# ScalarE makes the one-hots of a segment sum, VectorE the transposed ones of its picks

## The chip, the cores and the metric

The kernel runs on one core of a Trainium2 chip. The core has TensorE (PE in the profile), VectorE (DVE), ScalarE (ACT), GpSimd (POOL) and SyncE (SP, which here only issues DMAs). The metric is the device time of one execution in microseconds. Before the change it is 2724.81 us, the median of three runs (2723.3 to 2727.12).

## The reference, cut to what matters

A graph layer of 6250 nodes and 206250 edges (sorted by destination), beside an attention-like mixing of the same rows, and then a feed-forward layer of eight experts of which two are chosen for the whole input.

```python
def _L0_gnn_ref(x, edge_index, W, attn_l, attn_r, bias):
    h = (x @ W).reshape(n, HEADS, OUT_C)               # 8 heads of 32
    a1 = jnp.sum(h * attn_l, axis=-1)
    a2 = jnp.sum(h * attn_r, axis=-1)
    src, dst = (edge_index[0], edge_index[1])
    e = a1[src] + a2[dst]
    e = jax.nn.leaky_relu(e, negative_slope=NEG_SLOPE)
    seg_max = jax.ops.segment_max(e, dst, num_segments=n)
    ex = jnp.exp(e - seg_max[dst])
    denom = jax.ops.segment_sum(ex, dst, num_segments=n)
    alpha = ex / denom[dst]
    message = h[src] * alpha[:, :, None]
    out = jax.ops.segment_sum(message, dst, num_segments=n)
    ...
xn = _layernorm(x, axis=-1)
x = x + _L0_gnn_ref(xn, ...) + _L0_mix_ref(xn[None], ...)[0]
x = x + _L0_ffn_ref(_layernorm(x, axis=-1)[None], ...)[0]
```

## The kernel before

The first pass (to about 105 us) normalises the 49 tiles of 128 rows, multiplies them by W and stores a table `h_tab` of 264 columns per node (h and the term a1) in HBM. The last part (from about 2275 us) is the feed-forward layer.

Between them stands the edge loop, which the change touches. Edges go in columns of 128; two columns (G = 2) make a step, which belongs to one tile of 128 destination nodes; four steps (SB = 4), so eight columns (TB = 8), make a batch, and there are 214 batches (NB). Three of each batch's buffers exist (R3 = 3, index q): `ring` (gathered rows), `hot` (one-hots in f32, edges on partitions and nodes along the columns, 128x1024) and `hotT` (the transposed ones in bf16, nodes on partitions and edges along the columns, 128x1024). The loop over batches is written once per engine (`batch`, called by `phases`), each engine runs its own list in the order written, and semaphores tie them together. Per batch b the engines do this:

- GpSimd issues eight indirect DMAs (L582), each of which gathers 128 rows of `h_tab` into one column of `ring[q]`. It waits for the list of indices (`idx_ready`) and, per step, for the sum of batch b-3 that last read the buffer (`summed`).
- SyncE loads the destinations of batch b+3, the same row on all partitions, as bf16 into `hotT[q]` (L463, 256 KB), once the picks of that buffer are done (`a2c_picked`).
- ScalarE waits for the gathers of batch b, copies the indices of batch b+3 (L677), waits for `u_ready` of batch b+1 and makes its exponentials (L690, L691), then turns `hotT` of batch b+2 into one-hots in place: L682 squares (destination minus the partition's number), L684 takes the positive part of one minus that. Behind it stand ScalarE's parts of the side work (below).
- TensorE picks the destination's terms for batch b+1 with `hotT` (L868, it waits for `hotT_ready`), then does the sums of batch b, four steps of two products of `hot` and `ring` (L903).
- VectorE scales the messages (L1319, two halves) with ScalarE's exponentials, adds finished sums into `acc` (L1327, the sums of steps 2 and 3 of the batch before in between), makes `hot` of batch b+2 by one comparison (L1212), adds step 0, then makes the exponents of batch b+1 (`exponents`, L1297 to L1302, after its gathers have landed), and adds step 1.

Side work of the mixing is spread over the batches, three batches to one tile. In the 49 rounds called "qk" TensorE makes q and k in the batch with q = 0 (L910, L912, behind ScalarE's copy L743 of the round before); ScalarE squares them for q = 1 (L720, L721); VectorE scales them for q = 2 (L1364 to L1367); ScalarE squares again (L724, L726) and TensorE multiplies (L921, L923) and turns (L927). All of these ScalarE instructions stand behind the one-hots of their batch.

`pcol` holds minus the partition's number (L1117), `iota_p` the numbers 0 to 127 along the columns, `iota_b` a copy of it in PSUM (L1216), `dstT` the destinations with edges on partitions.

Of the kernel before, what the change touches and what calls it, by code (L numbers as in the profile page):

```python
# [109 lines left out]
def build(nc, x, src, dst, W, attn_l, attn_r, gnn_bias, W_qkv, b_qkv, W_out, b_out,  # L110
# [7 lines left out]
    with ExitStack() as ctx:  # L118
# [3 lines left out]
        def sem(name):  # L122
            return ctx.enter_context(nc.semaphore(name))
# [81 lines left out]
        pk_ex = bank[1][:, 0:TB * H].rearrange("p (j h) -> p j h", h=H)  # L205
        iota_b = bank[1][:, 2 * P:3 * P]
        seg_z = work[:, s1 + TB * P // 2:s1 + 3 * TB * P // 2].rearrange("p (h e) -> p h e", h=H)
# [118 lines left out]
        hotT_ready = sem("hotT_ready")  # L326
        dst_squared = sem("dst_squared")
        a2c_picked = sem("a2c_picked")
# [293 lines left out]
        def _(act):  # L622
# [55 lines left out]

            def transposed(b, q, n):

                act.wait_ge(dst_in[q], n * 16)
                nc.scalar.activation(hotT[q], hotT[q], ACT.Square, bias=pcol[:]).then_inc(dst_squared, 1)  # L682
                act.wait_ge(dst_squared, b + 1)
                nc.scalar.activation(hotT[q], hotT[q], ACT.Relu, bias=ones[:, 0:1], scale=-1.0).then_inc(hotT_ready, 1)  # L684

# [17 lines left out]
            nc.scalar.copy(acc[:, 0:A_COLS], acc[:, A_COLS:2 * A_COLS]).then_inc(acc_zero, 1)  # L703
            transposed(0, 0, 1)
            transposed(1, 1, 1)
            weights(0, 0)

            def batch(i, q, side, first):
                b = i * R3 + q
                last = isinstance(i, int) and i == IT  # L710
                if not last:
                    act.wait_ge(gathered[q], 16 * TB * (i + 1))
                    index(b + R3, q)
                    weights(b + 1, (q + 1) % R3)
                    transposed(b + 2, (q + 2) % R3, i + 1 if q < 1 else i + 2)
                if side == "qk":
# [78 lines left out]
        def _(pe):  # L795
# [95 lines left out]
            def batch(i, q, side, first):  # L891
# [4 lines left out]
                for s in range(SB):  # L896
                    if s % HS == 0:
                        pe.wait_ge(msg_ready, b * 2 + s // HS + 1)
                    if s == 0:
                        pe.wait_ge(den_ready, b + 1)  # L900
                    wait(pe, added, b * SB + s + 1 - len(MB))
                    for g in range(G):
                        ins = mm(bank[MB[(q * SB + s) % len(MB)]][:, 0:TW], hot[q][:, s * G + g, :], ring[q][:, s * G + g, :],  # L903
                                 start=(g == 0), stop=(g == G - 1))
                    ins.then_inc(summed, 1)
# [137 lines left out]
        def _(dve):  # L1043
# [66 lines left out]
            def lows():  # L1110
# [5 lines left out]
                own(v.tensor_copy(ucol, kcol.bitcast(I32)))  # L1116
                v.tensor_scalar(pcol[:], ucol[:, 0:1], -1.0, None, ALU.mult)  # L1117
                v.tensor_scalar(kcol, ucol, 1.0, None, ALU.add)
# [89 lines left out]

            def one_hots(b, q):

                wait(dve, summed, (b - R3 + 1) * SB)
                v.tensor_tensor(hot[q], iota_b.unsqueeze(1).to_broadcast([P, TB, P]),  # L1212
                                dstT[:, bass.ds(b * TB, TB)].unsqueeze(2).to_broadcast([P, TB, P]),
                                ALU.is_equal).then_inc(hot_ready, 1)

            own(v.tensor_copy(iota_b, iota_p[:]))  # L1216
            dve.wait_ge(steps_kept, 2 * KCH)
            dve.wait_ge(dst_stored, 16)
            one_hots(0, 0)
            one_hots(1, 1)  # L1220


# [67 lines left out]
            def exponents(b, q, n):  # L1290
# [11 lines left out]
                v.tensor_scalar(z[0], z[2], 0.0, None, ALU.min).then_inc(u_ready, 1)  # L1302

            exponents(0, 0, 1)

            def batch(i, q, side, first):
# [29 lines left out]
                if not last:  # L1336
                    one_hots(b + 2, (q + 2) % R3)
                if side == "mix" and first and q == 0:
# [198 lines left out]
```

## Time and profile before

| | us |
|---|---|
| median of three runs | 2724.81 |
| the profiled execution, its own time | 2721.37 |
| its span in the trace | 2719.6 |
| busy: PE, DVE, POOL, ACT | 2081.6, 1729.8, 1658.0, 882.6 |
| first gather of the edge loop begins, last one ends | 106.71, 2249.71 |
| mean granted TensorE clock | 0.838 |

The span is what lies between the first and the last instruction of the trace; 1.8 us of the execution's own time lie around it. "Idle before, releaser" names what ended an engine's waiting; "issue" is time in which the engine waited for nothing that the profile shows. A time in the timeline counts from the start of the span.

### The profile page before, as it was taken

How to read it: one execution, taken by the hardware profiler on the slowest of the kernel's cores; microseconds unless marked ns; L12 is line 12 of the kernel's file. 1: busy time of each engine (PE TensorE's matmuls, PEld its weight loads, DVE VectorE, ACT ScalarE, POOL GpSimd, SP SyncE). 2: the span in 40 equal slices, each digit the busy share in tenths (PEclk: the TensorE clock that was granted, in tenths of full speed). 3: DMA queues.
4: the chain of work that ended last, by engine and by line, in shares of the span. 5: the costliest groups of instructions: out<-in, count | busy, mean ns of one | idle time of the engine just before them, and what ended most of it. 6: DMA issues, size and time to landing. Idle time of an engine off the chain costs nothing.

```text
span 2719.6 us, 37147 instructions
## 1 busy us (share of the span) xinstructions
PE 2081.6 (77%) x8328; PEld 1421.3 (52%) x8329; DVE 1729.8 (64%) x3616; ACT 882.6 (32%) x1863; POOL 1658.0 (61%) x1763
## 2 busy tenths in 40 slices
PE   6677777777777777777777777888878763799997
PEld 4454445454445544554545545555555541477776
DVE  6666666666666666666666677677777668233334
ACT  3523333333333333333333332222222222333332
POOL 3377777777777777777777777777777770000000
PEclk9778888878888888778788788888888775899999
DMA  8655555555555555555555555555555550100000
GB/s 279 225 145 149 145 144 153 149 144 145 151 149 145 147 150 147 144 150 152 142 146 150 149 146 159 161 163 161 160 158 162 136 135 16 32 18 17 17 17 25
DMA packets 182607, 359.22 MB, mean 132 GB/s; under 512 B 39571, under 2 KB 92651, under 8 KB 182572
## 3 DMA queue, kind: packets, MB, share of 16 engines
q0 software_dynamic: 82848, 233.35, 32.0%
q1 hardware_dynamic: 98052, 123.87, 15.0%
q10 hardware_dynamic: 1672, 1.59, 0.2%
q8 instruction: 15, 0.25, 0.0%
q14 instruction: 20, 0.16, 0.0%
HBM read 325.91 MB, written 32.75 MB: 132 GB/s over the span
## 4 chain that ended last, share of the span: by engine, by line
PE 37%; DVE 16%; issue 15%; DMA 13%; ACT 11%; POOL 6%; DVEq 1%; ACTq 0%; POOLq 0%; SPq 0%
DMA work<-h_tab,idx 12%; PE bank L903 10%; PE bank L1016 6%; POOL work L582 6%; ACT work L682 5%; PE bank L1006 4%; DVE zs L1297 4%; PE bank L921 3%; PE bank L912 3%; DVE acc L1327 2%; DVE zb L1299 2%; DVE zb L1298 2%; DVE zb L1300 2%; PE bank L815 1%; PE bank L910 1%
## 5 line engine op out<-in xcount | busy, mean ns | idle before, releaser
L582 POOL DMA_INDIRECT work<-h_tab,idx x1712 | 1621.8, 947 | 522.5 <-issue 439.0
L903 PE MATMUL bank<-work 128*128 128x264 f32 x3424 | 1086.2, 469 | 302.5 <-DVE acc L1327 293.4
L903 PEld LDWEIGHTS bank<-work 128*128 128x128 f32 x3424 | 737.2, 230 | 559.9 <-DVE acc L1327 395.1
L1319 DVE TENSOR_TENSOR work<-work,bank 128x1024 f32<-128x1024 f32 x428 | 520.0, 1215 | 167.4 <-issue 149.7
L1327 DVE TENSOR_TENSOR acc<-bank,acc 128x264 f32 x854 | 365.2, 428 | 284.2 <-PE bank L903 279.9
L690 ACT ACTIVATE bank<-zb 128x64 f32<-128x64 f32 x214 | 48.7, 228 | 1453.4 <-DVE zb L1302 1453.4
L1212 DVE TENSOR_TENSOR work<-bank,cols 128x1024 f32<-128x1024 f32 x215 | 260.4, 1212 | 0.0
L684 ACT ACTIVATE work<-work,ones 128x1024 bf16<-128x1024 bf16 x215 | 246.8, 1148 | 7.0
L682 ACT ACTIVATE work<-work,pcol 128x1024 bf16<-128x1024 bf16 x215 | 243.5, 1132 | 9.0 <-DMA work<-dst_d 9.0
L609 POOL COPY work<-acc 128x768 f32 (+2 forms) x17 | 13.6, 803 | 369.4 <-PE bank L968 296.2
L1297 DVE TENSOR_REDUCE zs<-bank 128x128 f32<-128x384 f32 x214 | 118.0, 552 | 161.0 <-DMA work<-h_tab,idx 160.5
L1006 PE MATMUL bank<-work 128*128 128x384 f32 (+1 forms) x544 | 177.4, 480 | 13.9 <-DMA work<-L_ffn_b 7.7
L868 PEld LDWEIGHTS bank<-a2p,work 128*128 128x128 bf16 x1712 | 95.8, 108 | 168.1 <-issue 158.2
L868 PE MATMUL bank<-a2p,work 128*128 x1712 | 103.6, 199 | 84.5 <-ACT work L684 71.5
L921 PE MATMUL bank<-xn_c,k 128*128 128x257 f32 (+1 forms) x196 | 106.6, 643 | 80.4 <-ACT sq L726 80.4
L1006 PEld LDWEIGHTS bank<-work 128*128 128x128 f32 x544 | 100.6, 192 | 84.7 <-ACT work L777 8.5
L912 PE MATMUL bank<-wqkv,xnt_c 128*128 128x512 f32 x196 | 125.9, 777 | 0.0
L1483 DVE TENSOR_TENSOR wqkv<-bank,acc 128x256 f32<-128x256 f32 x49 | 20.8, 424 | 160.3 <-PE bank L1016 160.3
L910 PE MATMUL bank<-bqk,ones 1*128 1x512 f32 x98 | 54.2, 632 | 66.3 <-ACT q2t_c L743 66.3
L921 PEld LDWEIGHTS bank<-xn_c,k 128*128 128x128 f32 (+1 forms) x196 | 45.8, 289 | 107.2 <-ACT sq L726 103.5
L1016 PE MATMUL bank<-work 128*128 128x256 f32 x400 | 87.8, 379 | 0.0
L1016 PE MATMUL bank<-work,cols 128*128 128x256 f32 x384 | 84.2, 379 | 0.0
(236 smaller groups left out, 1878.4 us busy)
## 6 DMA issues: line engine op xcount, KB each, us to landing
work<-dst_d SPq DMA_DIRECT2D x216, 256.0 KB, 3.8
work<-h_tab,idx POOLq DMA_INDIRECT x1712
xx_d<-acc SPq DMA_DIRECT2D x49, 256.0 KB, 3.4
xnt_c<-xx_d SPq DMA_DIRECT2D x66, 128.0 KB, 3.7
h_tab<-acc SPq DMA_DIRECT2D x49, 132.0 KB, 2.9
xn_c<-xx_d SPq DMA_DIRECT2D x49, 128.0 KB, 2.3
q2t_d<-q2t_c SPq DMA_DIRECT2D x49, 128.0 KB, 1.9
out<-wqkv SPq DMA_DIRECT2D x16, 384.0 KB, 2.5
```

The costliest lines, as they stand in the source:

```text
L582: nc.gpsimd.indirect_dma_start(out=ring[q][:, j, :], out_offset=None, in_=h_tab, in_offset=bass.IndirectOffsetOnAxis(ap=idx[:, q, j:j + 1] ...
L682: nc.scalar.activation(hotT[q], hotT[q], ACT.Square, bias=pcol[:]).then_inc(dst_squared, 1)
L684: nc.scalar.activation(hotT[q], hotT[q], ACT.Relu, bias=ones[:, 0:1], scale=-1.0).then_inc(hotT_ready, 1)
L903: ins = mm(bank[MB[(q * SB + s) % len(MB)]][:, 0:TW], hot[q][:, s * G + g, :], ring[q][:, s * G + g, :], start=(g == 0), stop=(g == G - 1))
L912: ins = mm(bank[5][:], xnt_c[:, k, :], wqkv[:, k, 0:2 * C], start=False, stop=(k == KC - 1))
L921: mm(bank[6 + k][:, 0:C + 1], k2[0:n, k * P:(k + 1) * P], xn_c[0:n, :], start=begin, stop=end, skip_group_check=True)
L1006: ins = mm(bank[HB[f]][:, 0:n * P], w1_sb[:, f // FC, k, (f % FC) * P:(f % FC + 1) * P], x2t[p][:, k, 0:n * P], start=(k == 0), stop=(k == ...
L1016: ins = mm(bank[4 + j][:, 0:C], hT[p][:, f, j * P:(j + 1) * P], w2_sb[:, f // FC, f % FC, :], start=(f == 0), stop=(f == TOP * FC - 1))
L1212: v.tensor_tensor(hot[q], iota_b.unsqueeze(1).to_broadcast([P, TB, P]), dstT[:, bass.ds(b * TB, TB)].unsqueeze(2).to_broadcast([P, TB, P]) ...
L1297: link(v.tensor_reduce(zs[:], pk, AX.X, ALU.add))
L1319: v.tensor_tensor(m, m, ex, ALU.mult).then_inc(msg_ready, 1)
L1327: v.tensor_tensor(a, bank[MB[(q * SB + s) % len(MB)]][:, 0:TW], a, ALU.add).then_inc(added, 1)
```

## The change

ScalarE no longer makes `hotT`, but `hot`: for each of the eight columns of a batch one Square of 128x128 in f32, of `dstT` (a pointer to one number per partition as bias) minus `iota_p`, and over all eight columns one Relu of 1 - x in place, 128x1024 f32. VectorE no longer makes `hot` by a comparison of 128x1024 f32, but `hotT`: one tensor_scalar on 128x1024 bf16, in place, which compares each element with the partition's number. VectorE's new instruction stands where the old one stood, between the adds, ScalarE's where its old pair stood. TensorE waits for `hot_ready` itself. The copy `iota_b` goes, and the comparisons for batches 0 and 1 move behind the setup of the terms.

```diff
@@ ScalarE
-            def transposed(b, q, n):
-                act.wait_ge(dst_in[q], n * 16)
-                nc.scalar.activation(hotT[q], hotT[q], ACT.Square, bias=pcol[:]).then_inc(dst_squared, 1)
-                act.wait_ge(dst_squared, b + 1)
-                nc.scalar.activation(hotT[q], hotT[q], ACT.Relu, bias=ones[:, 0:1], scale=-1.0).then_inc(hotT_ready, 1)
+            def one_hots(b, q):
+                wait(act, summed, (b - R3 + 1) * SB)
+                for j in range(TB):
+                    ins = nc.scalar.activation(hot[q][:, j, :], iota_p[:], ACT.Square, bias=dstT[:, bass.ds(b * TB + j, 1)],
+                                               scale=-1.0)
+                ins.then_inc(hot_squared, 1)
+                act.wait_ge(hot_squared, b + 1)
+                nc.scalar.activation(hot[q], hot[q], ACT.Relu, bias=ones[:, 0:1], scale=-1.0).then_inc(hot_ready, 1)
...
-            transposed(0, 0, 1)
-            transposed(1, 1, 1)
+            one_hots(0, 0)
+            one_hots(1, 1)
...
-                    transposed(b + 2, (q + 2) % R3, i + 1 if q < 1 else i + 2)
+                    one_hots(b + 2, (q + 2) % R3)
@@ TensorE
                         pe.wait_ge(den_ready, b + 1)
+                        pe.wait_ge(hot_ready, b + 1)
@@ VectorE
-                v.tensor_scalar(pcol[:], ucol[:, 0:1], -1.0, None, ALU.mult)
+                v.tensor_scalar(pcol[:], ucol[:, 0:1], 1.0, None, ALU.mult)
...
-            def one_hots(b, q):
-                wait(dve, summed, (b - R3 + 1) * SB)
-                v.tensor_tensor(hot[q], iota_b.unsqueeze(1).to_broadcast([P, TB, P]),
-                                dstT[:, bass.ds(b * TB, TB)].unsqueeze(2).to_broadcast([P, TB, P]),
-                                ALU.is_equal).then_inc(hot_ready, 1)
-            own(v.tensor_copy(iota_b, iota_p[:]))
+            def transposed(b, q, n):
+                dve.wait_ge(dst_in[q], n * 16)
+                v.tensor_scalar(hotT[q], hotT[q], pcol[:], None, ALU.is_equal).then_inc(hotT_ready, 1)
+
             dve.wait_ge(steps_kept, 2 * KCH)
             dve.wait_ge(dst_stored, 16)
-            one_hots(0, 0)
-            one_hots(1, 1)
...
+            transposed(0, 0, 1)
+            transposed(1, 1, 1)
             exponents(0, 0, 1)
...
-                    one_hots(b + 2, (q + 2) % R3)
+                    transposed(b + 2, (q + 2) % R3, i + 1 if q < 1 else i + 2)
```

## Rows read from the trace of the kernel before

**Rows 1.** The page: span, busy time of each engine.
```profile
span 2719.6 us, 37147 instructions
PE 2081.6 (77%) x8328; PEld 1421.3 (52%) x8329; DVE 1729.8 (64%) x3616; ACT 882.6 (32%) x1863; POOL 1658.0 (61%) x1763
```

**Rows 2.** Source view of GpSimd's line L582: durations in ns, ends of its idle time.
```profile
L582 POOL DMA_INDIRECT work<-h_tab,idx x1712: 942/946/1711, 106.7 to 2248.8; - x191
  issue: 439.0, 1441
  PE bank L903: 66.4, 218
```

**Rows 3.** Windows view: length, busy PE, PEld, DVE, ACT, POOL, granted clock, DMA.
```profile
106.70:2249.70 2143.00, 1613.38 (x6396) 1086.83 (x6397) 1459.59 (x2873) 675.62 (x1466) 1621.77 (x1712) 0.82 0.55 149
```

**Rows 4.** Groups of VectorE by form: shapes, busy us, mean ns, idle before.
```profile
L1212 DVE TENSOR_TENSOR work<-bank,cols 128x1024 f32<-128x1024 f32 x215 | 260.4, 1212 | 0.0
...
L1471 DVE TENSOR_SCALAR work<-work,wsel 128x1024 f32<-128x1024 f32 x2 | 1.5, 753 | 0.2
```

**Rows 5.** Source view of L1366: min, median and max in ns.
```profile
L1366 DVE TENSOR_SCALAR q<-q,qs x49: 353/366/586, 153.8 to 1594.1; 128x256 f32<-128x256 f32 x49
```

**Rows 6.** Groups of ScalarE by form, columns as in rows 4.
```profile
L684 ACT ACTIVATE work<-work,ones 128x1024 bf16<-128x1024 bf16 x215 | 246.8, 1148 | 7.0
L682 ACT ACTIVATE work<-work,pcol 128x1024 bf16<-128x1024 bf16 x215 | 243.5, 1132 | 9.0 <-DMA work<-dst_d 9.0
...
L752 ACT ACTIVATE acc<-X,sc,rstd 128x256 f32<-128x256 f32 x39 | 19.4, 587 | 1.3 <-DVEq L1415 1.3
```

**Rows 7.** Timeline, start us, duration us: VectorE beside GpSimd around 1475.
```profile
1475.71 0.35 DVE L1367 TENSOR_SCALAR k<-k,qs 128x256 f32<-128x256 f32 x1
1475.80 1.07 POOL L582 DMA_INDIRECT work<-h_tab,idx  x1 [0.30 <-issue]
```

**Rows 8.** Timeline: L1302 beside GpSimd around 1164.
```profile
1164.11 0.20 DVE L1302 TENSOR_SCALAR zb<-zb 128x64 f32<-128x64 f32 x1
1164.15 0.97 POOL L582 DMA_INDIRECT work<-h_tab,idx  x1 [0.30 <-issue]
```

**Rows 9.** Timeline: setup of the terms, VectorE with two SBUF operands beside GpSimd.
```profile
114.66 0.97 DVE L1283 TENSOR_TENSOR a2c<-a2c,a2p 128x784 f32<-128x784 f32 x1
114.75 1.71 POOL L582 DMA_INDIRECT work<-h_tab,idx  x1 [0.30 <-issue]
```

**Rows 10.** Timeline of a qk round, 1002 to 1039, the lines that tie it.
```profile
1013.70 1.13 ACT L682 ACTIVATE work<-work,pcol 128x1024 bf16<-128x1024 bf16 x1
1014.87 1.15 ACT L684 ACTIVATE work<-work,ones 128x1024 bf16<-128x1024 bf16 x1
...
1021.78 0.56 DVE L1297 TENSOR_REDUCE zs<-bank 128x128 f32<-128x384 f32 x1 [2.52 <-DMA work<-h_tab,idx]
...
1024.05 0.95 POOL L582 DMA_INDIRECT work<-h_tab,idx  x1 [0.30 <-issue]
1024.07 0.35 DVE L1366 TENSOR_SCALAR q<-q,qs 128x256 f32<-128x256 f32 x1
...
1032.55 0.43 DVE L1327 TENSOR_TENSOR acc<-bank,acc 128x264 f32 x1 [2.82 <-PE bank L903]
...
1039.09 0.94 POOL L582 DMA_INDIRECT work<-h_tab,idx  x1 [0.30 <-issue]
```

**Rows 11.** Waits between 205 and 1595 us: us in total, times, longest.
```profile
DVE zs L1297 <- DMA work<-h_tab,idx: 82.2, 53, 2.5
...
PE bank L921 <- ACT sq L726: 76.2, 46, 2.1
...
PE bank L910 <- ACT q2t_c L743: 63.3, 46, 1.6
PE bank L868 <- ACT work L684: 55.8, 47, 1.4
```

**Rows 12.** The page's DMA issues: KB each, median us from issue to landing.
```profile
work<-dst_d SPq DMA_DIRECT2D x216, 256.0 KB, 3.8
```

More of the change, by code:

```diff
@@ L205, in build @@
         pk_ex = bank[1][:, 0:TB * H].rearrange("p (j h) -> p j h", h=H)
-        iota_b = bank[1][:, 2 * P:3 * P]
         seg_z = work[:, s1 + TB * P // 2:s1 + 3 * TB * P // 2].rearrange("p (h e) -> p h e", h=H)
@@ L326, in build @@
         hotT_ready = sem("hotT_ready")
-        dst_squared = sem("dst_squared")
+        hot_squared = sem("hot_squared")
         a2c_picked = sem("a2c_picked")
```

## The prediction

> **What bounds the kernel now.** I read the page first. TensorE is busiest with 77% of the span, VectorE has 64% and GpSimd 61% [rows 1]. That is a mean over three parts with different limits, so I looked next at the line with the most busy time, GpSimd's gathers. The source view tells when they begin and end: 1712 of them, the first at 106.7, the last at 2248.8, 946 ns each in the median [rows 2]. (2248.8 + 0.95 - 106.7) / 1712 is 1.252 us, and 0.946 + 0.30 is 1.25. So GpSimd goes from one gather to the next with only the 0.30 us that every issue costs: its idle time is 439.0 us in 1441 cases of "issue", and the 218 cases put down to TensorE are 66.4 us, again 0.30 each [rows 2]. It never stood waiting for a buffer. In this stretch of 2143 us TensorE is busy 1613, VectorE 1460 and ScalarE 676 us [rows 3]. The edge loop is bound by GpSimd, eight gathers or 10.0 us per batch, and everything else has to fit in that. The other 577 us of the span (106.7 before, 469.9 behind) contain no part of the change that is on a path, except the setup below.
>
> It follows that work taken from VectorE or ScalarE in the loop is worth nothing by itself. The questions are three: does the new work disturb GpSimd, does the lengthened ScalarE list become slower than GpSimd's pace, and does the setup move the first gather.
>
> **Part 1, VectorE's instruction.** What goes costs 1.21 us of VectorE, 215 times [rows 4]. What comes is a tensor_scalar with a pointer operand, 128x1024 in bf16. No row has that type on both sides. The same operation and shape in f32, in place, took 753 ns [rows 4], and with 256 columns 353 at least [rows 5]; so (753 - 353) / 768 = 0.52 ns per f32 column and 220 ns fixed. Half the bytes in half the time gives 220 + 267 = 0.49 us, an estimate; the bounds are 0.35 (the quarter-size row) and 0.75 (no gain from bf16). I take 0.49, since this operation moves a column in 0.52 ns where L1212, with its 1212 for 1024 columns, needs about twice that: its rate follows the operands. VectorE's own saving, 0.72 us per batch, lies beside GpSimd's 10.0 us and gives nothing.
>
> **Part 2, what it does to GpSimd.** Here the rows speak against the change. At 1475.71 a tensor_scalar of 0.35 us begins 0.09 us before a gather, and the gather takes 1.07 us instead of 0.95 [rows 7]. A small one of 0.20 us that starts 0.04 ahead still costs 0.02 [rows 8]. At 114.66 an instruction of 0.97 us costs 0.76 [rows 9]. In each case the loss is the time by which VectorE's instruction reaches into the gather, less 0.13: 0.26 - 0.13, 0.16 - 0.13, 0.88 - 0.13. And where the tensor_scalar begins just behind the gather's start (1024.07 against 1024.05) the gather keeps its 0.95 [rows 10]. L1212, with one operand in PSUM, stands in every batch with 1.21 us, and the gathers' median of 946 is all but their least, 942 [rows 2].
>
> So an instruction of length D that begins x before a gather costs D - x - 0.13, for x from 0.05 (below it GpSimd is first) to D - 0.13. VectorE's position against the 1.25 us beat is not fixed, since it follows landings and TensorE. Spread evenly, the loss per batch is (D - 0.18)^2 / 2 / 1.25. For D = 0.49 that is 0.038 us, and with 213 batches 8.2 us. For D = 0.35 it is 2.5 us, for D = 0.75 it is 28 us. These gathers are the path, so the loss counts in full.
>
> The Trainium skill (SBUF — State Buffer, section Who interferes with whom) says that a tensor_scalar in a two-port mode and GpSimd hold one shared port pair exclusively, each for its whole instruction, the second waiting for the first. The first half agrees with the rows. Taken word for word it would cost the gather all that the instruction reaches into it, D - x for every x up to D: 0.49^2 / 2 / 1.25 x 213 = 20 us instead of 8. The rows show 0.13 us less per meeting, so I go by them.
>
> **Part 3, ScalarE.** What goes is 1.13 + 0.03 + 1.15 = 2.31 us per batch [rows 6] (0.03 to 0.04 is the gap between the two [rows 10]). What comes: the pointer forms fit 0.84 ns per column and 0.28 fixed (1132 for 1024 columns [rows 6]), so a Square of 128 columns takes 0.38, in line with L752, whose 256 columns and two pointers take 0.587 [rows 6]. An L752 costs 19.4 / 39 = 0.50 us of busy time and lasts 0.59, so neighbours without a wait overlap by 0.09 us and they follow each other every 0.29. Eight are 8 x 0.29 + 0.09 = 2.41, the wait 0.03, the Relu 1.15: 3.59. That is 1.28 us more per batch, and ScalarE's busy time rises from 676 to 676 + 213 x 1.28 = 949 us of 2143. ScalarE isn't bound by that. But behind the one-hots stand L743, L724 and L726, for which TensorE waits in every qk round: 63.3 us for L743 and 76.2 for L726 in 46 rounds [rows 11]. Both are late because of the one-hots, so each gets later by 1.28, together 2.56 us per round of three batches.
>
> What absorbs it: VectorE waits for landed gathers before the exponents, 82.2 us in those 46 rounds, 1.79 a round [rows 11]. That is the round's true slack. To it comes what the change gives back: in one of the three batches TensorE's picks waited for L684, 55.8 us or 1.2 a round [rows 11], and `hotT` now comes from VectorE long before. From that wait VectorE could use only about 0.9, as the messages are late next. So a round has 1.79 + 0.9 = 2.7 us against 2.56 of new delay: just covered, on the mean. Rounds that are not covered hand their lag on, and the ring buffers it: the batch whose exponents began at 1021.78 had step 0 added at 1032.55, and its buffer was wanted at 1039.09 [rows 10], 6.5 us later. I put this term at zero, with 0 to 32 us as its bounds: 32 if each Square follows after 0.35 instead of 0.29, since 2 x 8 x 0.06 = 0.96 us more per round, less the 0.13 left, is 0.83, in 46 rounds 38, less the ring's 6.5.
>
> In the rounds that mix (and the last ones) ScalarE has no side work, and its 3.6 us stand beside a wait of several us for VectorE. The new wait of TensorE for `hot_ready` is for one-hots made two batches ahead; behind it are the sums, and it is covered by some 10 us. ScalarE's wait for `summed` asks for a batch that is already added when the exponents are made. VectorE's wait for `dst_in` has the adds and the exponents queued behind it, but the load took 3.8 us [rows 12] and was issued two batches before.
>
> **Part 4, the setup.** The two comparisons before the setup of the terms (2 x 1.21 us [rows 4]) go, so this setup comes about 1 us earlier (then it waits for TensorE). There L1283 makes two gathers lose 0.76 each (one of the two [rows 9]); shifted, at most one does. I take -0.9 us, bounds -1.5 and +0.5. VectorE then waits for the load of batch 1 ahead of the first exponents, but GpSimd wants the first buffer back only after 24 gathers, 30 us behind the first. The first gather itself waits for stored tiles and stays at 106.7.
>
> **The sum** against the profiled execution: 2721.4 + 8.2 - 0.9 = 2728.7. The median of the runs lay 3.4 us above that execution, so 2732 us is the forecast, slower by 0.27%.
>
> **Rivals.** (a) *No disturbance, the other side*: VectorE's instruction doesn't act on GpSimd (it runs one column at a time, or it falls where it hurts nothing). For it: such instructions run in every batch (L1302) and the gathers' median shows nothing of them [rows 2]; only single meetings do. Then 2724.8 - 0.9, 2724: no slower. (b) *Half speed*: the comparison takes 0.75; 2721.4 + 28 - 0.9 + 3.4 = 2752. For it: only the f32 rows are in the trace. The page's rule taken word for word, a gather that loses the whole overlap, is beside it: 2721.4 + 20 - 0.9 + 3.4 = 2744. (c) *ScalarE's list becomes the pace of the qk rounds*: from 0.3 us per Square on, the ring fills and GpSimd waits; at 0.35 it gives 2732 + 32 = 2764. For it: the cover of 2.7 against 2.56 is thin, and each Square computes an address first; against it: L1212 computed an address in every batch too, and its engine was never idle before it (0.0 [rows 4]). (d) The change doesn't do what it says: both halves are exact 0 and 1 from small integers, so this has no chance worth a number.
>
> **How the numbers follow.** The forecast has 0.45, (a) 0.27, (b) 0.08, the full overlap 0.04, (c) 0.16. What a measurement of this kernel can tell from no change is about 0.2%, 5.4 us, so between 2719 and 2730 counts as the same. The forecast's own range is 2727 to 2738, and a fourth of it lies below 2730. The range of 8 in 10 goes from 2722 to 2756: it takes in (a), (b) and the lower half of (c). Same is 0.27 + 0.11 less 0.04 for what of (a) may fall under 2719: 0.34. Slower is 0.62, faster 0.04.
>
> **What would show it.** The comparison in the groups at about 490 ns. GpSimd's gathers still 946 in the median, some 50 of them between 0.96 and 1.27, the last ending at about 2257 instead of 2249.7. ScalarE's Squares every 0.29. L921's and L910's waits for ScalarE longer by about 1.3 each, VectorE's wait for landings in the qk rounds down from 82 us towards nothing, and no idle time of GpSimd over 0.30. If that last one appears, (c) is right and the sum is too low; if the gathers keep 0.95 throughout, (a) is.

## The result, and the profile after

| | before | after |
|---|---|---|
| median of the runs, us | 2724.80 | 2775.95 (2769.65 to 2777.11) |
| ratio | | 1.0181, interval 1.0170 to 1.0192 |
| the profiled execution, its own time | 2721.37 | 2769.42 |
| first gather begins, last one ends | 106.71, 2249.71 | 107.20, 2298.47 |

The kernel became slower by 1.8%, 51 us, where 2732 us was forecast. The profiled executions differ by 48.0 us, and the last gather ends 48.8 us later: all of it arose in the edge loop. (The profiled execution of the kernel after was its fastest, 6.5 us under its median, where the one before lay 3.4 us under; so some 3 us of the 51 are in no trace.) The page after, its span and busy times:

```profile
span 2767.6 us, 40251 instructions
PE 2067.4 (75%) x8328; PEld 1410.2 (51%) x8329; DVE 1566.4 (57%) x3615; ACT 1161.6 (42%) x3368; POOL 1665.6 (60%) x1763
```

The window of the edge loop (length, busy PE, PEld, DVE, ACT, POOL, granted clock, DMA), to be read against [rows 3]:

```profile
107.20:2298.50 2191.30, 1600.00 (x6401) 1075.55 (x6401) 1298.59 (x2874) 953.10 (x2964) 1629.41 (x1712) 0.82 0.54 146
```

GpSimd bound this stretch before, so its gathers come first. The source view after, against [rows 2]:

```profile
L581 POOL DMA_INDIRECT work<-h_tab,idx x1712: 940/946/1708, 107.2 to 2297.5; - x191
  issue: 434.3, 1419
  PE bank L906: 112.7, 242
```

And the groups of the page, first of the kernel before, then of the one after (busy, mean ns | idle before):

```profile
L582 POOL DMA_INDIRECT work<-h_tab,idx x1712 | 1621.8, 947 | 522.5 <-issue 439.0
L912 PE MATMUL bank<-wqkv,xnt_c 128*128 128x512 f32 x196 | 125.9, 777 | 0.0
```
```profile
L581 POOL DMA_INDIRECT work<-h_tab,idx x1712 | 1629.4, 952 | 562.5 <-issue 434.3
L915 PE MATMUL bank<-wqkv,xnt_c 128*128 128x512 f32 x196 | 162.4, 978 | 0.0
```

The 48.8 us are two parts and a small rest. The gathers themselves take 7.6 us more (1629.4 against 1621.8), and GpSimd's idle time between them grew by 40.6 (the 562.5 against 522.5 of the groups also hold the wait before the first gather, 0.68 us now and 1.29 before). The last 0.5 is the later first gather. 38 gathers waited longer than the usual 0.305 us, 34 of them for TensorE's sums and four under "issue"; what they waited beyond it adds up to 40.7 us, the longest wait is 2.8, and all of them lie between 240 and 1640 us, in the qk rounds. GpSimd now waits for a buffer in most of the 48 rounds. The second group of each fence gives the first hint of why: the same 196 products of TensorE became 201 ns longer in the mean, though the change doesn't touch them.

What the new instructions cost, in the groups by form after:

```profile
L1215 DVE TENSOR_SCALAR work<-work,pcol 128x1024 bf16<-128x1024 bf16 x215 | 106.3, 495 | 3.3 <-DMA work<-dst_d 2.3 <-issue 1.0
L682 ACT ACTIVATE work<-iota_p,cols 128x128 f32<-128x128 f32 x1720 | 522.5, 386 | 0.0
L686 ACT ACTIVATE work<-work,ones 128x1024 f32<-128x1024 f32 x215 | 246.9, 1148 | 7.0
```

**A steady round.** The timeline after (start us, duration us) of the round that begins at 1035.23, from the exponents of one batch to those of the next:

```profile
1035.23 0.55 DVE L1295 TENSOR_REDUCE zs<-bank 128x128 f32<-128x384 f32 x1
1037.12 2.43 ACT L682 ACTIVATE work<-iota_p,cols 128x128 f32<-128x128 f32 x8
1039.59 1.15 ACT L686 ACTIVATE work<-work,ones 128x1024 f32<-128x1024 f32 x1
1040.64 0.35 ACT L745 COPY q2t_c<-bank 128x256 f32<-128x256 f32 x1
1041.14 1.09 PE L913 MATMUL bank<-bqk,ones 1*128 1x512 f32 x2 [2.65 <-ACT q2t_c L745]
1042.16 3.63 PE L915 MATMUL bank<-wqkv,xnt_c 128*128 128x512 f32 x4
1047.49 0.55 DVE L1295 TENSOR_REDUCE zs<-bank 128x128 f32<-128x384 f32 x1
1047.80 0.95 POOL L581 DMA_INDIRECT work<-h_tab,idx  x1 [1.26 <-PE bank L906]
...
1053.85 0.54 DVE L1295 TENSOR_REDUCE zs<-bank 128x128 f32<-128x384 f32 x1
...
1060.25 1.23 PE L924 MATMUL bank<-xn_c,k 128*128 128x257 f32 x2 [3.23 <-ACT sq L728]
...
1066.24 0.55 DVE L1295 TENSOR_REDUCE zs<-bank 128x128 f32<-128x384 f32 x1
```

The exponents follow each other after 12.26, 6.36 and 12.39 us, 31.0 a round, and no wait for a landed gather stands before any of them; GpSimd's own pace of 1.252 us gives 24 gathers in 30.05. So it has to wait 0.95 a round (here 1.26 - 0.30 at 1047.80). Such a round, whose length is set by ScalarE, TensorE and VectorE and not by GpSimd, is called tied below. The four products of L915 take 3.63 us. In the round of [rows 10] the same four took 1.98 behind a wait of 1.34 (before):

```profile
1007.09 1.09 PE L910 MATMUL bank<-bqk,ones 1*128 1x512 f32 x2 [1.34 <-ACT q2t_c L743]
1008.12 1.98 PE L912 MATMUL bank<-wqkv,xnt_c 128*128 128x512 f32 x4
...
1026.90 1.23 PE L921 MATMUL bank<-xn_c,k 128*128 128x257 f32 x2 [1.10 <-ACT sq L726]
```

The windows view gives the clock granted to the four products, after and then before:

```profile
1042.20:1045.50 3.30, 3.30 (x5) 1.15 (x5) 0.00 (x0) 0.00 (x0) 2.48 (x3) 0.52 0.87 216
```
```profile
1008.10:1010.10 2.00, 2.00 (x12) 0.94 (x12) 1.30 (x2) 0.00 (x0) 1.59 (x2) 1.00 0.92 198
```

0.52 is 1.2 GHz nearly throughout, 1.00 is 2.4 GHz.

**What a fall of the clock costs a round.** It falls in two places, at L913/L915 in the first step and at L924 in the third, and the same kernel has rounds with two falls, one, and none. From the timeline after, a round with none, from 1129.24:

```profile
1129.24 0.55 DVE L1295 TENSOR_REDUCE zs<-bank 128x128 f32<-128x384 f32 x1
1135.41 1.09 PE L913 MATMUL bank<-bqk,ones 1*128 1x512 f32 x2 [2.76 <-ACT q2t_c L745]
1136.43 1.98 PE L915 MATMUL bank<-wqkv,xnt_c 128*128 128x512 f32 x4
1140.08 0.55 DVE L1295 TENSOR_REDUCE zs<-bank 128x128 f32<-128x384 f32 x1
1146.63 0.55 DVE L1295 TENSOR_REDUCE zs<-bank 128x128 f32<-128x384 f32 x1
1153.03 0.70 PE L924 MATMUL bank<-xn_c,k 128*128 128x257 f32 x2 [3.12 <-ACT sq L728]
1157.69 0.55 DVE L1295 TENSOR_REDUCE zs<-bank 128x128 f32<-128x384 f32 x1
```

Its steps are 10.84, 6.55 and 11.06, together 28.45. Each fall adds 1.3 to 1.4 us: 12.26 instead of 10.84 in the first step, 12.39 instead of 11.06 in the third. The round from 258.71 to 288.04, with the fall at L924 alone (two pairs of 1.2 us there, and 1.98 at L915), takes 29.33, and those from 663.69 and 1530.67, with the fall at L915 alone, take 29.9. So none is 28.45, one is 29.3 to 29.9, and only two together, 31.0, exceed GpSimd's 30.05. Of 48 rounds the kernel before had both falls at full length in 8, the one after in 35, and in 5 more all of the first and part of the second. Its 48 rounds, 163.75 to 1653.52, are 1489.8 us; at 30.05 each they would be 1442.4. The difference of 47.4 is the 40.7 us of waiting, about 5 of longer gathers (7.6 x 144 / 213), and some 1.5 that stays open.

### The profile page after: what moved, and what is told of

Its sections match the earlier page's. It is cut to its first block, busy times and chain, and to the rows that moved or that the text cites. A ratio compares the mean times of both kernels' runs of the same rounds, so it can differ in the third digit from the quotient of the medians.

```text
span 2767.6 us, 40251 instructions
## 1 busy us (share of the span) xinstructions
PE 2067.4 (75%) x8328; PEld 1410.2 (51%) x8329; DVE 1566.4 (57%) x3615; ACT 1161.6 (42%) x3368; POOL 1665.6 (60%) x1763
## 4 chain that ended last, share of the span: by engine, by line
PE 43%; DVE 17%; issue 16%; ACT 11%; DMA 5%; DVEq 3%; POOL 3%; ACTq 1%; SPq 0%; POOLq 0%
PE bank L906 12%; ACT work L682 7%; PE bank L1019 6%; PE bank L915 6%; DMA work<-h_tab,idx 5%; PE bank L1009 4%; DVE zs L1295 4%; PE bank L924 4%; DVE acc L1327 3%; POOL work L581 3%; PE bank L913 2%; DVEq L1311 2%; DVE zb L1297 2%; DVE zb L1296 2%; DVE zb L1298 2%
## 5 line engine op out<-in xcount | busy, mean ns | idle before, releaser
L581 POOL DMA_INDIRECT work<-h_tab,idx x1712 | 1629.4, 952 | 562.5 <-issue 434.3
L906 PE MATMUL bank<-work 128*128 128x264 f32 x3424 | 1039.1, 452 | 291.8 <-DVE acc L1327 289.3
L906 PEld LDWEIGHTS bank<-work 128*128 128x128 f32 x3424 | 707.6, 221 | 538.6 <-DVE acc L1327 399.5
L682 ACT ACTIVATE work<-iota_p,cols 128x128 f32<-128x128 f32 x1720 | 522.5, 386 | 0.0
L686 ACT ACTIVATE work<-work,ones 128x1024 f32<-128x1024 f32 x215 | 246.9, 1148 | 7.0
L924 PE MATMUL bank<-xn_c,k 128*128 128x257 f32 (+1 forms) x196 | 111.2, 667 | 159.5 <-ACT sq L728 159.5
L915 PE MATMUL bank<-wqkv,xnt_c 128*128 128x512 f32 x196 | 162.4, 978 | 0.0
L913 PE MATMUL bank<-bqk,ones 1*128 1x512 f32 x98 | 58.0, 673 | 128.5 <-ACT q2t_c L745 128.5
L1009 PEld LDWEIGHTS bank<-work 128*128 128x128 f32 x544 | 101.1, 193 | 85.0 <-ACT work L779 8.5
L924 PEld LDWEIGHTS bank<-xn_c,k 128*128 128x128 f32 (+1 forms) x196 | 48.0, 302 | 179.8 <-ACT sq L728 172.3
L870 PE MATMUL bank<-a2p,work 128*128 x1712 | 95.9, 200 | 16.6 <-DVE work L1215 12.9
L1215 DVE TENSOR_SCALAR work<-work,pcol 128x1024 bf16<-128x1024 bf16 x215 | 106.3, 495 | 3.3 <-DMA work<-dst_d 2.3
L915 PEld LDWEIGHTS bank<-wqkv,xnt_c 128*128 128x128 f32 x196 | 49.1, 274 | 84.5 <-issue 84.5
L913 PEld LDWEIGHTS bank<-bqk,ones 1*128 1x128 f32 x98 | 14.3, 183 | 147.3 <-issue 147.3
```

Of the source, the lines that this page charges most:

```text
L581: nc.gpsimd.indirect_dma_start(out=ring[q][:, j, :], out_offset=None, in_=h_tab, in_offset=bass.IndirectOffsetOnAxis(ap=idx[:, q, j:j + 1] ...
L682: ins = nc.scalar.activation(hot[q][:, j, :], iota_p[:], ACT.Square, bias=dstT[:, bass.ds(b * TB + j, 1)], scale=-1.0)
L686: nc.scalar.activation(hot[q], hot[q], ACT.Relu, bias=ones[:, 0:1], scale=-1.0).then_inc(hot_ready, 1)
L870: ins = mm(bank[2][:, j * PARTS * AW:(j + 1) * PARTS * AW], hotT[q][:, j, :], a2p[:, bass.ds(ts[j // G], PARTS * AW)], start=True, stop=True)
L915: ins = mm(bank[5][:], xnt_c[:, k, :], wqkv[:, k, 0:2 * C], start=False, stop=(k == KC - 1))
L924: mm(bank[6 + k][:, 0:C + 1], k2[0:n, k * P:(k + 1) * P], xn_c[0:n, :], start=begin, stop=end, skip_group_check=True)
```

## The experiments

**Which half costs?** e1 leaves ScalarE without either job, so VectorE does the new comparison and the old one. e3 keeps the change but puts ScalarE's one-hots behind its side work, e4 keeps it and fills TensorE's waits.

e1_both_dve, VectorE makes both, ScalarE neither:

```diff
@@ ScalarE
-            one_hots(0, 0)
-            one_hots(1, 1)
...
-                    one_hots(b + 2, (q + 2) % R3)
@@ VectorE
+            def one_hots(b, q):
+                wait(dve, summed, (b - R3 + 1) * SB)
+                v.tensor_tensor(hot[q], iota_b.unsqueeze(1).to_broadcast([P, TB, P]),
+                                dstT[:, bass.ds(b * TB, TB)].unsqueeze(2).to_broadcast([P, TB, P]),
+                                ALU.is_equal).then_inc(hot_ready, 1)
...
+                    one_hots(b + 2, (q + 2) % R3)
                     transposed(b + 2, (q + 2) % R3, i + 1 if q < 1 else i + 2)
```

> The changed kernel, but VectorE makes both kinds of one-hots: the f32 ones by the old comparison of 1.21 us, the transposed ones by the new one of 0.49 us. ScalarE has neither. Theory A (two terms: in the qk rounds ScalarE's longer list and the fall of TensorE's clock behind it fill the ring, 40.7 us; VectorE's new instruction makes gathers longer, 8.1 us): the first term is gone, the second stays, so 2724.8 + 8 = 2733 us, no idle time of GpSimd over 0.31 us, gathers longer by some 8 us in the sum. Theory B (VectorE's new instruction is behind all of it, by holding GpSimd or by what follows from that): 2770 us or more. Theory C (ScalarE alone, VectorE's instruction costs nothing): 2725 us.

Measured: 2735.19 us against 2727.36 for the kernel before on that chip, ratio 1.0029 (1.0017 to 1.0040). Its gathers in the groups:

```profile
L582 POOL DMA_INDIRECT work<-h_tab,idx x1712 | 1633.1, 954 | 523.1 <-issue 451.7 <-PE bank L904 68.3 <-DMA h_tab<-acc 1.7
```

The idle time is that of before (522.5), the gathers are 11.3 us longer. Some 5 of these are 3 ns more in every gather (the median is 949 ns, as in e4 and e5 on the same chip, and 946 in the kernels before and after), and the kernel before is itself 2.6 us slower on this chip. VectorE's comparison costs some 8 us, and the waiting comes from ScalarE's half.

e3_side_first, ScalarE's one-hots at the end of its batch:

```diff
                     weights(b + 1, (q + 1) % R3)
-                    one_hots(b + 2, (q + 2) % R3)
...
+                if not last:
+                    one_hots(b + 2, (q + 2) % R3)
```

> The changed kernel with one edit: in ScalarE's batch the one-hots stand behind the side work (copy of q2t, the squares), not ahead of it. All work stays. Theory A: TensorE's waits for the copy and for the squares fall below those of the kernel before (63.3 and 76.2 us), its products with 512 columns run at the high clock again, GpSimd never waits: 2733 us with the 8 us of longer gathers. Theory B: unchanged, 2770. Theory C: 2725.

Measured: 2735.27, ratio 1.0031 (1.0019 to 1.0042).

```profile
L581 POOL DMA_INDIRECT work<-h_tab,idx x1712 | 1630.2, 952 | 522.0 <-issue 436.7 <-PE bank L907 72.5 <-ACT idx L676 12.8
```

No waiting is left with every one of ScalarE's new instructions still there (953.7 us busy in the loop). It is their place ahead of the copy and the squares that costs 40 us. TensorE no longer waits for the copy, and its four products take 1.98 us in 43 of 49 rounds.

**Is it the list's length, or the clock?** e4_filler keeps the order of the change and lets TensorE compute eight products that nobody reads ahead of each of the two waits; the text of the kernel is otherwise that of after.

```diff
+                        for _ in range(8):
+                            mm(bank[0][:, 0:TW], ident[:], wqkv[:, 0, 0:TW], start=True, stop=True)
```

(once behind the wait for `xnt_loaded`, ahead of that for ScalarE's copy, and once ahead of the wait for `k2_squared`)

> The changed kernel with one edit: eight products of 128x264 in f32 whose result nobody reads, into a free bank, ahead of each of TensorE's two waits for ScalarE in a qk round (about 2.3 us of work against waits of 2.65 and 3.3). ScalarE's list stays as long and as late. Theory A with the clock as a part of it: the clock is at its high level behind the waits, the four products of 512 columns take 2.0 instead of 3.6 us, a round would take 31.0 - 1.65 = 29.4 us, which is less than GpSimd's 30.1, so GpSimd doesn't wait: 2733 us. Rival D (ScalarE's delay alone fills the ring, the clock changes nothing): rounds stay at 31.0, 2770 us or a little more.

Measured: 2735.00, ratio 1.0027 (1.0016 to 1.0037). The window of 205 to 1595 us has a granted clock of 0.97; the clock of this window before was 0.82.

```profile
205.00:1595.00 1390.00, 1163.24 (x5537) 844.66 (x5536) 825.24 (x1848) 639.85 (x2035) 1052.88 (x1106) 0.97 0.54 147
```

GpSimd's idle time is 522.7. ScalarE's list is as long as in the kernel after, TensorE has more to do, and the waiting is gone. ScalarE's length alone doesn't make the rounds too long.

e7_filler_one keeps only the filler ahead of the wait for the copy (L745).

> As e4, but the unread products stand ahead of one of the two waits only, the one for the copy of q2t, behind which the products of 512 columns stand. Theory A: it is there that the clock cost 1.65 us a round, so this filler does nearly all: GpSimd waits under 5 us in all, 2733 to 2738 us. Rival (the clock behind the wait for the squares matters as much): half of the 40 us stays, 2755 us.

Measured: 2732.72 against 2722.01, ratio 1.0040 (1.0026 to 1.0054). Timeline, then GpSimd's group:

```profile
1041.26 3.72 PE L913 MATMUL bank<-wqkv,ident 128*128 128x264 f32 x16
1044.91 1.12 PE L915 MATMUL bank<-bqk,ones 1*128 1x512 f32 x2
1045.96 1.98 PE L917 MATMUL bank<-wqkv,xnt_c 128*128 128x512 f32 x4
```
```profile
L581 POOL DMA_INDIRECT work<-h_tab,idx x1712 | 1630.1, 952 | 521.9 <-issue 446.1 <-PE bank L906 61.5 <-ACT idx L676 14.3
```

The filler occupies TensorE for 3.7 us of every round and ends later than the wait that it fills; the four products still take 1.98, now in 49 of 49 rounds. The first step is 11.45 instead of 12.24, the third keeps its fall and its 12.40 in about 30 rounds, and the round is 30.2. One of the two falls taken away is enough to hide ScalarE's whole addition. (The profile is of the fastest of five executions. The median lies 4.7 us over that of e6 on the same chip, and what makes these few us is open.)

**Is VectorE's 8 us the meeting with GpSimd?** e5_side_first_psum is e3 with the comparison as a tensor_tensor against a column copied to PSUM:

```diff
-                v.tensor_scalar(hotT[q], hotT[q], pcol[:], None, ALU.is_equal).then_inc(hotT_ready, 1)
+                v.tensor_tensor(hotT[q], hotT[q], pcol_b.unsqueeze(1).to_broadcast([P, TB, P]), ALU.is_equal).then_inc(hotT_ready, 1)
```

> As e3, and VectorE's comparison is a tensor_tensor against a copy of the partition's numbers in PSUM, so with one operand in SBUF, as the old one of 1.21 us. Against e3 it changes VectorE's instruction alone. Theory A: it takes 1.2 us instead of 0.5, the gathers keep 0.95, the sum of what gathers exceed 946 ns by falls from some 8-12 us to 4 or less, and the time is that of the kernel before, 2724 us, 8 less than e3, though VectorE does 150 us more work. Rival (the longer gathers come from something else in the changed kernel): same as e3.

Measured: 2726.46 against 2727.36, ratio 0.9998 (0.9989 to 1.0007). The comparison takes 1209 ns instead of 495, and the kernel is 8.8 us faster than e3 on the same chip.

```profile
L582 POOL DMA_INDIRECT work<-h_tab,idx x1712 | 1626.4, 950 | 522.6 <-issue 446.4 <-PE bank L908 63.4 <-ACT idx L677 11.9
```

Of that, the two profiles show 3.8 us in the gathers (1630.2 against 1626.4); their spans differ by 5.5, the medians by 8.8. The two executions differ in the median gather too, 946 ns in e3 and 949 in e5. What the gathers take beyond 1712 times their own median is 10.6 us in e3 and 1.7 in e5, 8.9 less. That the 3 ns have nothing to do with the comparison is likely, as e1 and e4 have 949 with the tensor_scalar, but what they come from stays open.

e2_psum is the same comparison in the order of the change, so with the tied rounds:

> The changed kernel with VectorE's comparison against a column in PSUM (1.2 us, one operand in SBUF) and ScalarE's list as in the change. Theory A: in the qk rounds the rounds are tied by ScalarE and TensorE at 31.0 us, so the 5.5 us by which gathers grew there were hidden in GpSimd's waiting; only those of the other rounds come back. So 3 to 4 us less than the changed kernel, about 2772, and GpSimd's waiting rises from 40.7 to some 46 us. Rival: the two terms add everywhere, then 8 us less, 2768.

Measured: 2851.59 against 2722.01, ratio 1.0482 (1.0463 to 1.0502). That is 131 us over the kernel before, where about 47 were expected.

```profile
L582 POOL DMA_INDIRECT work<-h_tab,idx x1712 | 1621.0, 947 | 655.7 <-issue 416.4 <-PE bank L907 209.4 <-ACT idx L677 28.6
```

The gathers are back at 947 ns, but the waiting is 93 us more than in the kernel after. The expectation took VectorE's 0.72 us per batch as hidden. It isn't once GpSimd has stopped being the pace: the middle step, where nothing else changed, is 7.09 instead of 6.36, longer by just that 0.72. The same sentence stands in the prediction (Part 1: VectorE's saving "gives nothing"). But this is the smaller part. The 48 rounds take 1578.7 us instead of 1489.8; of the 88.9 more, 34 lie in the middle steps, 45 in the first and 10 in the third. 46 of 48 rounds have both falls (35 in the kernel after), and 30 first steps take 13.8 to 14.1 us, where the kernel after has 8: there TensorE's two products ahead of the four run at the low clock too. Why that comes so much more often here, no run shows.

**How near is the edge?** e6_pairs makes four Squares of 256 columns in place of eight of 128; every second column then gets its neighbour's destination, so the sums are of other edges.

```diff
-                for j in range(TB):
-                    ins = nc.scalar.activation(hot[q][:, j, :], iota_p[:], ACT.Square, bias=dstT[:, bass.ds(b * TB + j, 1)],
+                for j in range(0, TB, 2):
+                    ins = nc.scalar.activation(hot[q][:, j:j + 2, :], iota_p[:].unsqueeze(1).to_broadcast([P, 2, P]),
+                                               ACT.Square, bias=dstT[:, bass.ds(b * TB + j, 1)],
```

> The changed kernel with four Squares of 256 columns in place of eight of 128 (every second column of edges gets the bias of its neighbour, so its one-hots are those of other edges; the work is otherwise all there). ScalarE's list gets shorter by 4 x 0.19 = 0.76 us per batch, so 0.5 us longer than in the kernel before instead of 1.3. Theory A: a round is 31.0 - 2 x 0.76 = 29.5 us even at the low clock, under GpSimd's 30.1: no waiting, 2733 us. Rival (any lengthening of ScalarE's list costs about in proportion, 40 x 0.5 / 1.3): 2748 us.

Measured: 2727.98 against 2722.01, ratio 1.0024 (1.0014 to 1.0033). GpSimd's idle time is 522.8, no waiting. ScalarE's Squares cost 363.1 / 215 = 1.69 us per batch instead of 522.5 / 215 = 2.43, so 1.48 a round less on the path; even its rounds with both falls (18 of 48) then fit, 31.0 - 1.5 being 29.5.

e9_nine goes the other way, with a ninth Square of 128 columns per batch, into a tile that nobody reads:

```diff
+                nc.scalar.activation(wg[:, 0, 0:P], iota_p[:], ACT.Square, bias=dstT[:, bass.ds(b * TB, 1)],
+                                     scale=-1.0).then_inc(hot_squared, 1)
                 for j in range(TB):
...
-                act.wait_ge(hot_squared, b + 1)
+                act.wait_ge(hot_squared, b * 2 + 2)
```

> The changed kernel with a ninth Square of 128 columns per batch, into an unused tile. ScalarE's list gets longer by 0.30 us. Theory A: the 46 to 48 qk rounds are tied by two passes through that list, so each takes 2 x 0.30 = 0.6 us more, 31.6, and the time rises by 28 us to 2804. Rival (ScalarE's list ties a round once): 14 us more, 2790. Rival (the rounds aren't tied by it): unchanged, 2776.

Measured: 2835.59 against 2722.01, ratio 1.0423 (1.0406 to 1.0441). By the ratios that is 66 us over the kernel after, where 28 were expected. Two rounds of its timeline:

```profile
719.59 1.09 PE L915 MATMUL bank<-bqk,ones 1*128 1x512 f32 x2 [2.94 <-ACT q2t_c L747]
720.61 3.67 PE L917 MATMUL bank<-wqkv,xnt_c 128*128 128x512 f32 x4
...
751.19 1.90 PE L915 MATMUL bank<-bqk,ones 1*128 1x512 f32 x2 [2.93 <-ACT q2t_c L747]
753.02 3.78 PE L917 MATMUL bank<-wqkv,xnt_c 128*128 128x512 f32 x4
```

The first kind of round is the 31.0 + 0.6 that was expected, the other has the products of L915 at the low clock too and takes 33.2. They alternate. The kernel after has 8 such first steps, of 13.8 to 14.0 us. 0.3 us of ScalarE per batch cost 66 us of kernel here, where the larger step from four Squares to eight (0.74 us per batch) went from nothing to some 40.

**Does the loss per meeting follow the instruction's length?** e8_extra_op is e3 with a second comparison ahead of the needed one (f32 in, bf16 out, 128x1024, into a tile that nobody reads):

```diff
+                wait(dve, hotT_ready, b * 2)
+                v.tensor_scalar(spare, iota_p[:].unsqueeze(1).to_broadcast([P, TB, P]), pcol[:], None,
+                                ALU.is_equal).then_inc(hotT_ready, 1)
```

> The kernel of e3 (side work first) with a second comparison per batch on VectorE, from the numbers 0 to 127 in f32, repeated, to an unused bf16 tile of 128x1024, ahead of the one that is needed; nobody reads its result. Theory A with the loss by (D - 0.18)^2 / 2 / 1.25 per batch: D should be 0.75 if the repeated f32 operand keeps two columns per cycle, so 28 us more than e3, 2763 us, from longer gathers alone and with no waiting. If it runs one column at a time (1.28 us) it takes no second port and e3's 2735 stays. Rival (each meeting costs a fixed 0.1 us or so): 5 us more or less, 2740.

Measured: 2769.48 against 2723.39, ratio 1.0165 (1.0151 to 1.0179), 1.3% over e3, so 36 us where 28 were expected.

```profile
L582 POOL DMA_INDIRECT work<-h_tab,idx x1712 | 1671.2, 976 | 522.3 <-issue 443.7 <-PE bank L908 67.1 <-ACT idx L677 10.7
L1218 DVE TENSOR_SCALAR wg<-iota_p,pcol 128x1024 bf16<-128x1024 f32 x215 | 164.3, 764 | 2.5 <-DMA work<-dst_d 1.5 <-issue 1.0
```

No waiting, gathers 41 us longer than in e3 (1671.2 against 1630.2). Two meetings from its timeline, the first with the instruction behind the gather's start, the second with it ahead:

```profile
484.37 1.05 POOL L582 DMA_INDIRECT work<-h_tab,idx  x1 [0.30 <-issue]
484.56 0.75 DVE L1218 TENSOR_SCALAR wg<-iota_p,pcol 128x1024 bf16<-128x1024 f32 x1
...
1088.08 0.75 DVE L1218 TENSOR_SCALAR wg<-iota_p,pcol 128x1024 bf16<-128x1024 f32 x1
1088.19 1.45 POOL L582 DMA_INDIRECT work<-h_tab,idx  x1 [0.31 <-issue]
```

In the second it reaches 0.64 us into the gather and costs 0.50 (1.45 - 0.95): the reach less 0.13. Over the 122 meetings of the run in which the instruction began at least 0.085 us ahead and reached further than 0.13 in, this law gives 36.2 us and the trace has 36.1, with a median difference of 2 ns. In ten more it began 0.05 to 0.085 ahead: these gathers lost nothing, and VectorE's instruction took 0.78 to 0.81 us instead of 0.745. The first of the two lines is not in the law: begun 0.19 behind the gather's start, the instruction still costs 0.10. Such cases are those that begin up to about 0.47 behind and end later than 0.83 into the gather. They cost what lies beyond 0.83, up to 0.39 us, and together 12.7 us. Begun later than 0.47, the instruction costs the gather nothing, but takes up to 0.99 us itself. The expected 28 us had no such cases and spread the meetings evenly, which they aren't.

## Why the prediction was right and wrong

**Part 1, right in its number.** The comparison takes 495 ns; 0.49 us was worked out from f32 rows. The sentence that VectorE's saving gives nothing holds only while GpSimd is the pace; e2 shows it worth 0.72 us in a tied round.

**Part 2, right in mechanism and size, with one bound off.** The gathers are 7.6 us longer (8.2 predicted). In the kernel after some 117 of them exceed 952 ns, 44 did before, and a meeting looks as forecast:

```profile
388.74 0.47 DVE L1215 TENSOR_SCALAR work<-work,pcol 128x1024 bf16<-128x1024 bf16 x1
388.84 1.20 POOL L581 DMA_INDIRECT work<-h_tab,idx  x1 [0.30 <-issue]
```

The instruction, 475 ns long here, reaches 0.38 into the gather and costs it 0.25. The bound of 0.05 us, below which GpSimd is first, was read from a narrow instruction [rows 8]; for the wide ones it lies at about 0.085. At 2194.84 the comparison began 0.08 ahead of a gather, which kept its 0.94 us, and took 0.54 us itself; in the trace of before all nine meetings in which L1366 or L1367 began 0.06 to 0.08 ahead went the same way. e1, e3, e4, e6 and e7, which differ in all but this instruction, lie at 1.0024 to 1.0040, and e5, without it, at 0.9998. Rival (a), no disturbance, falls, and so does (b), half speed. The rule of the Trainium skill (SBUF — State Buffer, section Who interferes with whom), that the second of the two is blocked for the whole of the first one's instruction, would make the meeting at 388.84 cost 0.38 and the one of e8 at 1088.19 0.64; the traces have 0.25 and 0.50.

**Part 3, wrong, and here the 40 us lie.** Its sizes for ScalarE were good: 386 ns per Square (0.38), one every 522.5 / 1720 = 0.304 us (0.29), ScalarE busy 953 us (949), each of TensorE's two places behind ScalarE later by what was said (counted from the exponents, the products behind the copy start after 5.91 us, before after 4.61; those behind the squares after 6.40, before after 5.12), the wait for landings in the qk rounds gone, and the relief 1.10 a round (0.9 in the text): the middle step is 6.36, before it was 9.98 with 2.52 of waiting, 7.46.

The size of this relief was luck, though, for it doesn't come from the picks. The kernel before has middle steps without a wait for a landing, and there the picks waited 1.22 us for ScalarE and the step still took 7.09:

```profile
413.68 0.55 DVE L1297 TENSOR_REDUCE zs<-bank 128x128 f32<-128x384 f32 x1
418.09 0.57 PE L868 MATMUL bank<-a2p,work 128*128 x8 [1.22 <-ACT work L684]
420.77 0.54 DVE L1297 TENSOR_REDUCE zs<-bank 128x128 f32<-128x384 f32 x1
```

In e2 that wait is gone and VectorE's comparison is as long as the old one, and the middle step is 7.09 again. So 0.73 of the 1.10 is VectorE's own shorter instruction, the saving that Part 1 put at nothing, and at most 0.37 is the picks.

The step that failed is "each gets later by 1.28, together 2.56 us per round". It takes for granted that what TensorE does behind the longer wait keeps its length. It doesn't: the granted clock falls behind the wait, and the four products take 3.63 us instead of 1.98. Worked for a round, before to after: the first step 9.32 to 12.26, of which 1.26 is ScalarE (10.58 with the products at full clock, in the round from 258.71) and 1.7 the clock; the middle -1.10; the third 11.12 to 12.39, 1.27, ScalarE alone, as the fall at L921 was there already. Without the clock's part in the first step the round is 29.33 and is hidden under GpSimd's 30.05, as forecast; with it, it is 31.0. The "2.7 us of cover against 2.56" were about right in size, and there was nothing in them for a second price of the same wait.

How often TensorE lost the clock at the four products (over 3.0 us for the four, of 49 rounds), by the mean wait for the copy ahead of them:

| kernel | wait for ScalarE's copy, us in total / times = mean | slow groups of four |
|---|---|---|
| e1 | none | 2 |
| e3 | none | 6 |
| e5 | none | 7 |
| e8 | none | 13 |
| before | 66.3 / 48 = 1.38 | 18 |
| e6 | 92.8 / 48 = 1.93 | 27 |
| after | 128.5 / 48 = 2.68 | 42 |
| e2 | 131.6 / 48 = 2.74 | 47 |
| e9 | 141.0 / 48 = 2.94 | 49 |
| e4, e7 (wait filled with products) | | 0 |

In e1, e3, e5 and e8 TensorE doesn't wait ahead of these products; in all their slow rounds it came to them with the clock already low (the two products ahead take 2.07 us instead of 1.12). Among the kernels that wait the share grows with the wait, but a single wait decides nothing: behind 2.76 us at 1135.41 the products kept the full clock, and in the kernel before waits of 1.34 were followed by 1.98 in one round and 3.44 in another. That the idle time is the cause and not some other effect of ScalarE's delay is shown by e4 and e7, which keep the delay and take the idle time away. The loss was in the trace of before as well, in 18 of 49 rounds, and its group gave the means to see it: 777 ns a product where the fastest took 592.

**The rivals.** (c), ScalarE's list becomes the pace of the qk rounds, is what happened, as the idle time of GpSimd shows; the time that it was given, 2764, lies 12 below the measured one. But its condition was wrong. It was to decide at 0.35 us per Square and to begin at 0.30, and it came at 0.304 with TensorE's clock as the term that carried it over (e4 and e7 have the same 0.304 and no waiting). By its own account 0.304 instead of 0.29 is 2 x 8 x 0.014 = 0.22 us a round against 0.13 left, 0.09 in 46 rounds, 4 us, which is less than the ring's 6.5.

**Part 4, not seen.** The first gather starts 0.5 us later instead of at the same time; in the eleven traces it starts between 105.5 and 107.7, so this can't be put down to the change. The 0.9 us saved in the setup don't show: the gathers before 130 us are 2.1 us over their usual length in both kernels, and two of them take 1.71 us in both (from 114.99 and 117.00 after), where at most one was forecast to.

**The sum.** 2721.4 + 0.5 + 7.6 + 40.6 - 0.8 is 2769.3, and the profiled execution took 2769.4; the 0.8 is what the stretch behind the last gather is shorter by (469.1 us, 469.9 before).

## What to carry to other kernels

Slack found on an engine that waits is not yet cover for a delay: before a wait of TensorE is made longer, price the work behind it at the low clock too, and look in the trace for rounds where it already ran so. Where two such falls can meet in one round, the cost is a step and not a slope; from four Squares to eight nothing became 40 us, and a ninth cost 66 more. The cheap remedy is order: instructions that make something needed two batches later go behind those on which another engine waits now (e3 gives back all of the 40 us), and a short VectorE instruction of the kind that delays GpSimd can be worse than one more than twice as long that doesn't (e5).

## What the runs showed of the hardware

- One fall of the granted clock to 1.2 GHz behind a wait costs a step of this kernel 1.3 to 1.7 us, and about 3 us where the two products ahead of the four are slow as well (first steps of 13.8 to 14.0 us against 10.8). What GpSimd can't hide of it is 40 us, 1.5% of the kernel. The Trainium skill (TensorE: Matmul & The Clock Gate, section What's actually happening) says, for modelling, that the ramp penalty is under 1% of a typical kernel's span; it speaks of the ramp at a kernel's start, and here the clock falls again in nearly every round, so the measured number decides.
- Products that nobody reads, put into TensorE's wait, pay for themselves though they end after it (e7: 3.7 us of them per round, the round shorter by 0.8).
- A wide tensor_scalar of VectorE (256 to 1024 columns) delays a GpSimd gather by its reach into it less 0.13 us if it began 0.085 us or more before; begun behind the gather's start it costs only what it lasts beyond some 0.83 us of it (0.10 us at 484.37), and nothing if it begins later than about 0.47 (e8); then VectorE's instruction is the one that gets longer (0.99 us instead of 0.745). The same comparison as a tensor_tensor with an operand in PSUM (1209 ns) costs nearly nothing (e5).
